# The second attention's preparation of a group spread across the border of two groups

### What does this kernel compute?

```python
def _L1_xattn_ref(x, y, q_w, q_b, kv_w, kv_b, qn_w, qn_b, kn_w, kn_b, out_w, out_b):
    q = (x @ q_w.T + q_b).reshape(b, s1, H, hd).transpose(0, 2, 1, 3)
    kv = (y @ kv_w.T + kv_b).reshape(b, s2, 2, H, hd).transpose(2, 0, 3, 1, 4)
    k, v = (kv[0], kv[1])
    q = _layernorm(q, qn_w, qn_b)       # over the 8 channels of a head
    k = _layernorm(k, kn_w, kn_b)
    q = _apply_rope(q) * scale
    attn = jax.nn.softmax(jnp.einsum('bhqd,bhkd->bhqk', q, k), axis=-1)
    o = jnp.einsum('bhqk,bhkd->bhqd', attn, v).transpose(0, 2, 1, 3).reshape(b, s1, c)
    return o @ out_w.T + out_b

x = x + _L0_xattn_ref(_layernorm(x), ctx, ctx, ...)
x = x + _L0_ffn_ref(_layernorm(x), ...)
x = x + _L1_xattn_ref(_layernorm(x), ctx, ...)
x = x + _L1_ffn_ref(_layernorm(x), ...)      # 16 gated experts
```

### Which lines change?

The table of the second attention gets new places. The preparation of group g + 1 now begins at unit 9 of group g - 1 (its places are negative) and runs to unit 17 of group g, so the preparations of two groups overlap. `side_steps` adds the steps of group g + 2 for this. PE's waits for banks 6 and 7 are set anew for the new order; POOL's steps are put in that order. On PE the side steps come behind the output steps of a unit instead of ahead of them. Groups 1 and 2 of the second attention are written out on PE, ACT, DVE and POOL, where a loop ran them before.

```diff
                 {"stats": 0, "var": 0, "xh": 1, "xt": 2, "project": (2, 3, 4, 5), "lo": (2, 3, 4, 5),
...
-                {"stats": 0, "var": 0, "xh": 1, "xt": 2, "project": (2, 3, 3, 4), "sum": (3, 3, 4, 4), "newton": 5,
-                 "scale_k": 5, "scale_q": 5, "rope1": 5, "rope2": 5, "hi": (5, 8, 10, 12), "lo": (5, 9, 11, 13), "rest1": 6,
-                 "rest2": 7, "turn": (6, 10, 13, 16), "move_q": (6, 10, 13, 16), "move1": (6, 10, 13, 16), "move2": (7, 11, 14, 17), "move3": (8, 12, 15, 17)})
+                {"stats": -7, "var": -7, "xh": -6, "xt": -5, "project": (-4, -1, 1, 2), "sum": (-3, 0, 2, 3), "newton": 4,
+                 "scale_k": 4, "scale_q": 4, "rope1": 5, "rope2": 5, "hi": (6, 9, 10, 12), "lo": (7, 10, 11, 13), "rest1": 6,
+                 "rest2": 7, "turn": (8, 10, 13, 16), "move_q": (8, 10, 13, 16), "move1": (8, 10, 13, 16),
+                 "move2": (9, 11, 14, 17), "move3": (9, 12, 15, 17)})
...
-            for group, shift in ((g, -UNITS), (g + 1, 0)):
+            for group, shift in ((g, -UNITS), (g + 1, 0), (g + 2, UNITS))[0:2 + layer]:
...
                     def xt(_):
-                        wait(pe, L.q_sb, GROUP * g)
+                        wait(pe, L.q_sb, GROUP * g - 2 * layer)
...
-                        if s == 1:
-                            k_moved(GROUP * g)
-                        if s >= 2:
-                            wait_taken(GROUP * g + s - 1)
+                        if layer == 0 or g == 0:
+                            if s == 1:
+                                k_moved(GROUP * g)
+                            if s >= 2:
+                                wait_taken(GROUP * g + s - 1)
+                        elif s == 1:
+                            k_moved(GROUP * g - 1)
+                        elif s == 2:
+                            pe.wait_ge(L.q_sb, GROUP * g)
+                        elif s == 3:
+                            k_moved(GROUP * g)
...
                             k_moved(GROUP * g + s)
+                        if layer == 1 and s >= 2 and g + 1 < GROUPS:
+                            wait_taken(GROUP * (g + 1) + s - 1)
...
-                         with_more(side_steps(layer, g, prepare), extra), side_first=True)
+                         with_more(side_steps(layer, g, prepare), extra), side_first=layer == 0)
...
-                with pe.Fori(1, GROUPS - 1) as g:
-                    group(g, {})
+                if layer == 1:
+                    for g in range(1, GROUPS - 1):
+                        group(g, {})
+                else:
+                    with pe.Fori(1, GROUPS - 1) as g:
+                        group(g, {})
...
+            def second_attention():
+
+                bias(0)
                 for s in range(GROUP):
...
+                    square(0, s)
+                for g in range(GROUPS):
+                    more = g + 1 < GROUPS
+                    scale_keys(g, 0)
+                    scale_keys(g, 1)
+                    move_v(L1, g, 0, g == 0)
+                    if more:
+                        token_rstd(L1, g + 1)
+                        bias(g + 1)
+                    move_v(L1, g, 1, g == 0)
+                    if more:
+                        square(g + 1, 0)
+                    move_v(L1, g, 2, g == 0)
+                    if more:
+                        square(g + 1, 1)
+                    move_v(L1, g, 3, g == 0)
+                    if more:
+                        square(g + 1, 2)
+                        square(g + 1, 3)
```

More of the change, by code:

```diff
@@ L441, in first_steps @@
         def first_steps(layer, prepare, done=(), step_scores=None, step_mt=None):
-            side = side_steps(layer, -1, lambda g: {n: f for n, f in prepare(g).items() if n not in done})
+            side = side_steps(layer, -1, lambda g: {n: f for n, f in prepare(g).items() if g or n not in done})
             for n in range(UNITS):
@@ L557, in token_rstd @@
                 nc.gpsimd.tensor_tensor(rstd[:], vpe[:], mhalf[:, 0:GROUP], ALU.pow).then_inc(L.rstd_ready, 1)
-            def move_v(L, layer, g, first, more):
-                for s in range(GROUP):
[L562 to L600, removed]
+            def move_v(L, g, s, first):
+                pool.wait_ge(L.v_ready, GROUP * g + s + 1)
+                if not first:
+                    pool.wait_ge(L.pv_done, UNITS * (g - 1) + TILES * (s + 1))
+                v = VR[:, s, :].rearrange("p (h d) -> p h d", d=D)
+                if L is L0:
+                    i = nc.gpsimd.tensor_tensor(V[:, s, :, 0:D], v, ones[:].rearrange("p (h d) -> p h d", d=D), ALU.mult)
+                else:
+                    i = nc.gpsimd.tensor_tensor(V[:, s, :, 0:D], v, bqkv[:, 2 * C:3 * C].rearrange("p (h d) -> p h d", d=D), ALU.add)
+                i.then_inc(L.v_moved, 1)
@@ new lines, in first_attention, with group, bias @@
+            def first_attention():
+                def group(g, first, more=True):
+                    for s in range(GROUP):
+                        if s == GROUP - 1 and more:
+                            token_rstd(L0, g + 1)
+                        move_v(L0, g, s, first)
+                group(0, True)
+                with pool.Fori(1, GROUPS - 1) as g:
+                    group(g, False)
+                group(GROUPS - 1, False, more=False)
+            def bias(g):
+                pool.wait_ge(L1.xh_ready, GROUP * g + GROUP)
+                xg = X[:, g * GROUP:(g + 1) * GROUP, :]
+                nc.gpsimd.tensor_tensor(xg, xg, bo[:].unsqueeze(1).broadcast_to([128, GROUP, C]), ALU.add).then_inc(L1.bias_done, 1)
@@ new lines, in square, with scale_keys @@
+            def square(g, s):
+                pool.wait_ge(L1.qc_ready, GROUP * g + s + 1)
+                nc.gpsimd.tensor_tensor(SQ[:, s, :], QC[:, s, :], QC[:, s, :], ALU.mult).then_inc(L1.sq_ready, 1)
+            def scale_keys(g, i):
+                r = FIRST_REST[i]
+                pool.wait_ge(L1.kn_ready, 2 * g + i + 1)
+                heads = [128, r.stop - r.start, H, D]
+                k_out = QKF[:, r, 1, :].rearrange("p s (h d) -> p s h d", d=D)
+                kn = SQ[:, r, C:2 * C].rearrange("p s (h d) -> p s h d", d=D)
+                nc.gpsimd.tensor_tensor(k_out, kn, knw[:].unsqueeze(1).unsqueeze(1).broadcast_to(heads), ALU.mult)\
+                    .then_inc(L1.kn_step, 1)
+                pool.wait_ge(L1.kn_step, 2 * g + i + 1)
+                nc.gpsimd.tensor_tensor(k_out, k_out, knb[:].unsqueeze(1).unsqueeze(1).broadcast_to(heads), ALU.add)\
+                    .then_inc(L1.k_ready, 1)
@@ L602, in _ @@
             token_rstd(L0, 0)
             nc.gpsimd.memset(QD[:].rearrange("p s t j k -> p (s t j k)").bitcast(F32), 0.0).then_inc(zeros, 1)
-            attention(L0, 0)
+            first_attention()
             for i in range(2):
@@ L621, in _ @@
             token_rstd(F, GROUPS - 1)
-            attention(L1, 1)
+            second_attention()
             def route(g):
@@ L1030, in attention @@
                 group(0, {})
-                with act.Fori(1, GROUPS - 1) as g:
-                    group(g, {})
+                if layer == 1:
+                    for g in range(1, GROUPS - 1):
+                        group(g, {})
+                else:
+                    with act.Fori(1, GROUPS - 1) as g:
+                        group(g, {})
                 group(GROUPS - 1, more)
@@ L1337, in attention @@
                 group(0, {})
-                with dve.Fori(1, GROUPS - 1) as g:
-                    group(g, {})
+                if layer == 1:
+                    for g in range(1, GROUPS - 1):
+                        group(g, {})
+                else:
+                    with dve.Fori(1, GROUPS - 1) as g:
+                        group(g, {})
                 group(GROUPS - 1, more)
```

### What did one profiled run look like?

One profiled execution on the slowest core, in us unless ns is written; L12 is line 12 of the kernel. 1 busy time (PEld: TensorE's weight loads), 2 busy tenths in 40 slices (PEclk: granted clock), 3 DMA queues, 4 the chain that ended last, 5 costly groups with the idle time before them and its releaser, 6 DMA issues.

```text
span 577.9 us, 10382 instructions
## 1 busy us (share of the span) xinstructions
PE 449.4 (78%) x3466; PEld 351.7 (61%) x3466; DVE 414.3 (72%) x1134; ACT 323.2 (56%) x741; POOL 144.2 (25%) x135
## 2 busy tenths in 40 slices
PE   1579979898589693766885886798688888999696
PEld 1356657566357573544654564565577777787686
DVE  7467857587857888758758847777478898884644
ACT  1567959689352224745954955785444726628320
POOL 5000100001520123122033032110262643533600
PEclk9879989899597997688987977899877999999889
DMA  7502111112000000010111110110000000000001
GB/s 201 180 20 55 39 37 39 32 46 50 6 14 2 1 19 19 19 37 18 39 34 22 33 23 9 27 38 20 0 2 0 1 2 19 1 2 18 2 0 37
DMA packets 24522, 16.80 MB, mean 29 GB/s; under 512 B 4128, under 2 KB 22176, under 8 KB 24352
## 3 DMA queue, kind: packets, MB, share of 16 engines
q1 hardware_dynamic: 24480, 16.26, 11.3%
HBM read 6.82 MB, written 1.05 MB: 14 GB/s over the span
## 4 chain that ended last, share of the span: by engine, by line
PE 45%; DVE 29%; ACT 14%; issue 9%; POOL 2%; ACTq 0%; DVEq 0%; POOLq 0%
PE bank L697 6%; PE bank L899 4%; PE bank L741 3%; PE bank L712 3%; PE bank L726 3%; PE bank L750 3%; PE bank L724 3%; DVE XH L1184 2%; PE bank L685 2%; ACT P L1011 2%; PE bank L684 2%; PE bank L843 2%; ACT KT L999 2%; PE bank L845 2%; DVE TH L1599 2%
## 5 line engine op out<-in xcount | busy, mean ns | idle before, releaser
L1303 DVE TENSOR_REDUCE negm<-bank 128x4 bf16<-128x512 f32 x128 | 87.3, 687 | 19.3 <-PE bank L712 17.5
L1011 ACT ACTIVATE P<-bank 128x512 f32<-128x512 f32 x128 | 77.2, 604 | 24.7 <-PE bank L726 23.6
L712 PE MATMUL bank<-KD,QT 128*128 128x512 f32 x128 | 69.2, 547 | 13.7 <-DVE negm L1303 8.3
L697 PE MATMUL bank<-ident,QK 128*128 128x128 f32 x256 | 42.7, 322 | 38.6 <-DVE QK L1195 23.3
L726 PE MATMUL bank<-QD,KT 128*128 128x512 f32 x128 | 65.0, 508 | 0.0
L697 PEld LDWEIGHTS bank<-ident,QK 128*128 128x128 f32 x256 | 34.9, 166 | 47.1 <-DVE QK L1195 27.0
L724 PE MATMUL bank<-MT,sel 128*128 128x128 bf16 x512 | 54.5, 232 | 0.0
L843 PE MATMUL bank<-wqkv_hi,QK 128*128 128x384 f32 x128 | 49.4, 386 | 2.9 <-DVE wide L1481 2.5
L557 POOL TENSOR_TENSOR rstd<-vpe,mhalf 128x4 f32<-128x4 f32 x16 | 16.2, 1012 | 139.1 <-DVE vpe L1178 139.1
L845 PE MATMUL bank<-wqkv_hi,QK 128*128 128x384 f32 x128 | 46.3, 362 | 0.0
L844 PE MATMUL bank<-wqkv_lo,QK 128*128 128x384 f32 x128 | 46.0, 360 | 0.0
(11 more groups left out here) (198 smaller groups left out, 1055.8 us busy)
## 6 DMA issues: line engine op xcount, KB each, us to landing
QD<-QT SPq DMA_DIRECT2D x128, 64.0 KB, 2.1
CT<-ctx_dram SPq DMA_DIRECT2D x8, 256.0 KB, 3.3
wide<-wqkv_dram SPq DMA_DIRECT2D x1, 1536.0 KB, 6.6
X<-x_dram SPq DMA_DIRECT2D x4, 256.0 KB, 5.4
out_dram<-X SPq DMA_DIRECT2D x4, 256.0 KB, 2.0
wmo<-wmo_dram SPq DMA_DIRECT2D x1, 512.0 KB, 6.9
wkv<-wkv_dram SPq DMA_DIRECT2D x2, 128.0 KB, 3.5
HT<-wg_dram SPq DMA_DIRECT2D x1, 192.0 KB, 5.6
```

The source lines that it names most:

```text
L697: i = nc.tensor.transpose(bank[SIDE[w]][:, t * S:(t + 1) * S], QK4[:, s, w, 4 * t:4 * t + 4].rearrange("p h a d -> p (h a d)"), ident[:])
L712: nc.tensor.matmul(bank[S_BANK[n % 2]][:], QT[:, s, t, :], KD[:, s % 2, t].rearrange("p j k -> p (j k)"), start=True, stop=True).then_inc( ...
L1011: nc.scalar.activation(P[:, n % PRING, :], bank[ST_BANK[n % 2]][:], ACT.Exp, scale=SCORE_SCALE)\
L1303: V_.tensor_reduce(negm[:, s, 4 * t:4 * t + 4], bank[S_BANK[n % 2]][:].rearrange("p (j k) -> p j k", j=4), AX, ALU.max, negate=True).then_ ...
```

### How long did it take before?

| | value |
|---|---|
| Median of three runs | 577.86 us |
| The profiled execution's own time | 579.68 us |
| Its span | 577.9 us |
| Mean granted clock of TensorE | 0.892 of full speed |
| PE busy in the span | 449.4 us (78%) |
| DVE busy | 414.3 us (72%) |
| ACT busy | 323.2 us (56%) |
| POOL busy | 144.2 us (25%) |

### Faster or slower?

New time over old: 1.0125, so slower.

The changed kernel takes 584.8 us (median of 4 runs, 582.64 to 589.13) against 578.3 us before (now four runs, 575.81 to 580.78): a ratio of 1.0125, 95% interval 1.0073 to 1.0176. The forecast was 563 us.

The account below looks back on a forecast made before the run. The prediction took a mid-group chain in the second attention, where PE waits, as the bound, with no engine full. Waits of 23.8 us less 6, 2 and 1 us gave a 14.8 us gain: 563 us, 80% range 555 to 573.

Parts of the forecast that it names:

- No engine is full, and PE waits for the chain in the middle of a group: Second attention: PE, DVE and ACT busy 33.04, 33.13 and 29.66 of 45.00 us; PE waits between last projection and first turn.
- The stalls ahead of the first turn (5.45 + 5.27 + 5.26 us) and ahead of the first projection (7.5 us in three) go: PE's waits for DVE's QK and, about 2.6 us per group, ACT's copy ATT; all gone would give 23.8 us.
- With the first turn at unit 8 six units cover the chain: Last projection at unit 2 and first turn at unit 8 put six units instead of two over squares through split.
- Stalls that go are time gained, since they lie on the path: Both PE waits count in full, 23.8 us, because scores and exponentials queue behind them in PE's order.
- Sharing banks 6 and 7 costs 6 us: Second and third projection wait for ACT's copies of the previous group's turned tiles, about 2 us more in each of three groups.
- the way to end slower: Shared banks chain the engines, 7.2 us of waits in each group; with 4 us ahead of group 0, about 581 us; slower 0.08.
- 2 us more ahead of group 0: Group 1's statistics, normalization and first two projections move into the stretch where DVE is busy 34.56 of 44.00 us: 2 us lost.
- 1 us for a DVE that is fuller in a shorter period: DVE stays at 33 us in a second-attention group period shrinking to about 39 us; 1 us left for it.
- 14.8 us in all, and so 563 us: Net gain for the whole kernel: 23.8 - 6 - 2 - 1 = 14.8 us, giving 563 us; faster by over 0.5% at 0.85.

### Why was the prediction wrong?

A group's attention runs in 16 units. The split (ACT's and DVE's part) writes a sequence's QK in two parts, the turn is PE's transposing of them, and ACT then copies the turned tiles to QT, KD and KT, which the scores read.

The main cause of the 6.5 us loss is the later place of the split and the turn of the next group's first two sequences. With these places alone put back the changed kernel took 563.24 instead of 584.8 us. The other parts of the change are all gains or nothing. Medians, with what each step adds:

| kernel | us | ratio to before | step, us |
|---|---|---|---|
| before | 578.4 | | |
| + output steps first on PE | 566.22 | 0.9782 | -12.2 |
| + groups written out | 567.15 | 0.9802 | +0.9 |
| + preparation begun seven units sooner | 563.24 | 0.9741 | -3.9 |
| + first split one or two units later, first turn two, second split one = the change | 584.8 | 1.0125 | +21.6 |

The second row was timed on another chip, where the kernel before took 579.74 us; by the ratio the order is worth 12.6 us.

The price of the late places holds by another way: the late places and the new order on the kernel before took 588.67 us (ratio 1.018), 22.4 us more than the order alone. The early start and the written-out groups together then took that to 584.8 us, 3.9 us less, where the table has 3.0 us for the two.

- **No engine is full, and PE waits for the chain in the middle of a group.** Right. With much the same busy times a middle group took 44.8 us before, 45.3 us after and 40.7 us with the old places of split and turn.
- **The stalls ahead of the first turn (5.45 + 5.27 + 5.26 us) and ahead of the first projection (7.5 us in three) go.** Partly. After the change 1.89, 1.90 and 1.90 us of the first and 1.33 and 0.74 us of the second are left. So 15.7 of 23.5 us went, not all.
- **With the first turn at unit 8 six units cover the chain.** This is the step that failed. In groups 1 and 2 the later turn covered almost nothing that the early start had not covered, and it cost time behind it. Ahead of the turn, in group 1, PE waited 5.27 us before the change, 4.13 us with the new order and the groups written out, 1.94 us with the early start added and the turn still at unit 6, and 1.90 us with the turn at unit 8. Group 2 shows the same (1.94 and 1.90 us); in group 0 the wait fell from 3.63 to 1.89 us. On the old table, without the early start, the later turn left 0.89 us in group 1, but with a new wait of 3.25 us for DVE's ON just ahead of it. The second and third of the four waits in group 1:

```profile
305.49 1.97 PE L701 MATMUL bank<-ident,QK 128*128 128x128 f32 x8 [4.13 <-DVE QK L1207]
```

```profile
298.69 1.54 PE L734 MATMUL bank<-ident,QK 128*128 128x128 f32 x6 [1.94 <-DVE QK L1240]
```

- **What stands behind the turn was not looked at.** The scores of unit 10 need what ACT copies out of the turned tiles: at unit 6 four units lie between, at unit 8 two. PE waited 2.55, 2.88 and 2.55 us there, in the second and third case for ACT's KD by name (the first is put down to issue). Putting only the first sequence's places back to the old ones (turn at unit 6) gained 6.5 us, 8.1 us by the ratios.
- **The second sequence's split, one unit later, was not looked at at all.** It costs the most, 15.1 us (14.1 us by the ratios), the difference between the kernel with only the first sequence's places put back (578.31 us) and the one with the second split put back too (563.24 us). In the first of them DVE does the statistics of the group after next, left over from unit 9, and MT, a maximum and ON of unit 10 before it comes to the split, and the turn of unit 10 waited 3.79 us for it where it had waited for nothing. From unit 10's transposed scores to unit 11's it took 7.3, 7.3 and 5.4 us in groups 0, 1 and 2, against 2.8 us with the split put back. This price was measured only with the early start in place, whose statistics are part of what the split stands behind; what the split alone costs without it was not run.
- **Stalls that go are time gained, since they lie on the path.** Not in group 1. From the kernel with order and written-out groups to the one with the early start too, group 1 lost 2.2 us of the wait ahead of the turn and 1.7 us ahead of the first projection, but took 40.65 instead of 40.83 us. The projections left units 2 to 4 (9.3 us there before, 5.8 us with the early start) and came back as work and waits at units 11, 12 and 15. The early start gained in group 0 (44.14 to 39.61 us) and in group 2 (40.82 to 36.97 us, with no group after the next to prepare).
- **Sharing banks 6 and 7 costs 6 us.** Too much. PE waited 9.5 us for ACT's KT in the changed kernel, 8.7 us of it ahead of projections (2.18, 1.32, 1.57, 1.05, 1.57 and 1.05 us), but it had waited 8.2 us for KT before, ahead of turns: 1.2 us more. The waits stand ahead of the second and the fourth projection, not of the second and third as forecast. The same banks were also named as the way to end slower, and that was wrong: with the banks shared and only the split and turn put back the kernel took 563.24 us.
- **2 us more ahead of group 0.** Nearly right for the early start itself, which moved the first transposed scores from 240.43 to 243.06 us, 2.6 us. The late places added the rest of the 6.4 us (246.80 us).
- **1 us for a DVE that is fuller in a shorter period.** Not separated by any run. With the old places of split and turn DVE was busy 32.29 of 40.00 us in group 1.
- **The order on PE and the written-out groups.** The forecast gave the order no price, a term put at nothing without a reason. It is worth 12.2 us alone, the largest gain in the change. Writing the groups out made no difference that shows (567.15 against 566.22 us, ratios 0.9802 and 0.9782).
- **14.8 us in all, and so 563 us.** The early start brought 3.9 us. That the kernel with the old places of split and turn took 563.24 us, the very time forecast, is chance: most of its gain is the order, which the forecast had left out.

A lower clock of TensorE goes with the waits and adds to the loss. Around the late turn (312 to 329 us) the granted clock was 0.70, and PE's eight transposes of the second turn took 1.97 us; with the old places it was 1.00 in the same part of group 1 (303 to 314 us), and they took 1.04 us. Over the whole execution PE was busy 450.6 us in the changed kernel and 443.9 us with the old places, with 3466 instructions in both. The windows, after and then with the old places of split and turn:

```profile
312.00:329.00 17.00, 11.11 (x78) 8.12 (x79) 12.15 (x39) 9.94 (x21) 4.55 (x6) 0.70 0.06 13
```

```profile
303.00:314.00 11.00, 8.40 (x83) 5.77 (x82) 10.69 (x34) 9.43 (x21) 3.60 (x5) 1.00 0.23 48
```

The Trainium skill, "TensorE: Matmul & The Clock Gate", Part 1 (The HAM clock gate), says that the array's clock is either 1.2 GHz, after idling, or 2.4 GHz, when it has been busy; the two durations of the same eight transposes, 1.97 and 1.04 us, agree with that, being nearly two to one. PE's busy time grew by 6.7 of the 20.2 us between the two profiled executions, at the same number of instructions; beyond that the shares of the slower clock and of the waits were not separated.

### What carries over to other kernels?

In a pipeline of engines that each run their steps in program order, a step's place has two distances: to what it waits for and to what waits for it. Moving it later to cover one eats the other; count both, check that the wait is still there to be covered once the change's other parts are in, and look up what stands ahead of the step in its new unit, on every engine of its chain. When a change has several parts, time each alone: here the one-line order of steps that came along with it was worth 12 us, and one sequence's split moved by one unit took back more.

### What did the runs show that was not expected?

A step moved by one unit of some 2.8 us cost 15.1 us. In the profiled executions it cost 2.3 us ahead of group 0 and 4.2, 3.7 and 2.4 us in groups 0 to 2, so about one unit, or more, at each of its four places. Around the wait of 3.79 us on PE the other engines stood too: ACT 4.14 us until the turn had filled its bank, DVE's next maximum 1.46 us for PE's scores, and the turn itself took 1.97 us at the lower clock where it had taken 1.04 us. And doing the output's transposes ahead of a turn, which took 1.0 to 2.0 us, spared DVE a wait where it was looked at and shortened the whole kernel by 2.2% (ratio 0.9782), though PE's order alone changed; PE's busy time fell from 449.4 to 444.1 us at the same 3466 instructions, with a mean granted clock of 0.909 against 0.892.
